# Attention with two full-height score products per tile in place of three, the maximum as an operand row, and f32 probabilities

**Trace summary.** One profiled execution on the slowest core, in us unless ns is written; L12 is line 12 of the kernel. 1 busy time (PEld: TensorE's weight loads), 2 busy tenths in 40 slices (PEclk: granted clock), 3 DMA queues, 4 the chain that ended last, 5 costly groups with the idle time before them and its releaser, 6 DMA issues. The chain is left out here.

```text
span 3053.9 us, 62177 instructions
## 1 busy us (share of the span) xinstructions
PE 2747.6 (90%) x19032; PEld 1664.2 (54%) x19032; DVE 2242.5 (73%) x3690; ACT 1860.5 (61%) x2969; POOL 1574.0 (52%) x1650
## 2 busy tenths in 40 slices
PE   6899999999999998548898998998989989999967
PEld 3466666666666665225555555555555555555543
DVE  3577777677776674449969879789698797896964
ACT  2599999999999994136535545455365454553531
POOL 2266666666666663107717447267175472671751
PEclk7799999999999999779999999999999999999978
DMA  3100000000000000222303213223033131231311
GB/s 77 59 17 21 21 16 21 16 21 21 16 21 16 21 27 1 21 83 98 124 24 127 86 58 106 62 86 117 27 123 100 54 111 62 86 107 37 111 39 42
DMA packets 166143, 174.17 MB, mean 57 GB/s; under 512 B 58256, under 2 KB 123792, under 8 KB 157904
## 3 DMA queue, kind: packets, MB, share of 16 engines
q1 hardware_dynamic: 166096, 173.59, 18.1%
HBM read 166.27 MB, written 7.27 MB: 57 GB/s over the span
## 5 line engine op out<-in xcount | busy, mean ns | idle before, releaser
L667 POOL TENSOR_TENSOR probs_l<-probs,probs_h 128x512 f16<-128x512 f32 x512 | 591.9, 1157 | 433.3 <-ACT probs_h L827 433.3
L868 DVE TENSOR_REDUCE neg_max<-bank 128x2 bf16<-128x512 f32 x512 | 339.8, 683 | 218.6 <-PE bank L706 214.7
L1098 PE MATMUL bank<-xT_hi,w_in_h 128*128 128x512 f16 x1152 | 447.8, 389 | 28.3 <-DVE conv L1399 28.3
L1098 PE MATMUL bank<-xT_lo,w_in_h 128*128 128x512 f16 x1152 | 446.6, 388 | 0.0
L1098 PE MATMUL bank<-xT_hi,w_in_l 128*128 128x512 f16 x1152 | 444.4, 386 | 0.0
L1399 DVE SCALAR_TENSOR_TENSOR conv<-bank,chan,conv 128x510 f32<-128x510 f32 (+2 forms) x480 | 351.2, 744 | 56.1 <-ACT conv L1264 27.5
L1425 DVE TENSOR_SCALAR acum_slot<-acum_slot,steps_slot 128x128 f32<-128x128 f32 x1024 | 367.9, 435 | 0.0
L827 ACT ACTIVATE probs_h<-probs 128x512 f16<-128x512 f32 x512 | 322.5, 630 | 25.8
L1573 POOL TENSOR_TENSOR g_t<-acum_slot,cb_diag 128x512 f32<-128x512 f32 x256 | 330.4, 1312 | 12.9 <-PE bank L1138 10.4
L1555 POOL COPY steps_slot<-steps 128x40 f32 (+1 forms) x64 | 13.9, 217 | 600.5 <-DVE xdt L1410 599.6
L822 ACT ACTIVATE probs<-bank 128x512 f32<-128x512 f32 x512 | 300.4, 587 | 5.0 <-POOL probs_l L667 1.1
(11 more groups left out here) (258 smaller groups left out, 6486.8 us busy)
## 6 DMA issues: line engine op xcount, KB each, us to landing
acum_slot<-acum_rows SPq DMA_DIRECT2D x64, 1024.0 KB, 4.9
in_raw<-_L_attn_b_in_proj_w_dram SPq DMA_DIRECT2D x128, 256.0 KB, 4.4
rope_raw<-in_L_attn_a_Wq_rope_dram SPq DMA_DIRECT2D x64, 256.0 KB, 2.9
out_raw<-L_attn_b_out_proj_w_dram SPq DMA_DIRECT2D x64, 256.0 KB, 4.8
grow_slot<-grow_rows SPq DMA_DIRECT2D x128, 128.0 KB, 5.0
in_raw_first<-_L_attn_b_in_proj_w_dram SPq DMA_DIRECT2D x16, 256.0 KB, 4.8
content_slot<-qc_rows SPq DMA_DIRECT2D x64, 48.0 KB
x_resid<-in_L_attn_a_x_dram SPq DMA_DIRECT2D x1, 2048.0 KB, 10.5
```

Of the source, the lines that this page charges most:

```text
L667: nc.gpsimd.tensor_tensor(probs_p[u][1][:, :, :].rearrange("p t q -> p (t q)"), probs[u % 2][:, :], probs_p[u][0][:, :, :].rearrange("p t ...
L868: nc.vector.tensor_reduce(neg_max[u % 4][:, :], s_bank[u % 2][:, :] .rearrange("p (t k) -> p t k", t=2), AX.X, ALU.max, negate=True).then_ ...
L1098: last = nc.tensor.matmul(b_proj[h][:, :], x, w, start=i == 0, stop=i == len(passes) - 1)
```

**Timings so far.**

| what | value |
|---|---|
| median of three runs | 3055.9 us |
| the profiled execution, its span | 3053.9 us |
| TensorE busy | 2747.6 us (90%) |
| VectorE busy | 2242.5 us (73%) |
| ScalarE busy | 1860.5 us (61%) |
| GpSimd busy | 1574.0 us (52%) |

**Reference program.**

```python
def _layernorm(x, axis=-1, eps=1e-05): ...

def attention(x, Wq_down, Wq_up, Wq_rope, Wkv_down, Wk_up, Wv_up, Wk_rope, Wo):   # x: (4, 256, 512)
    N_HEADS, HEAD_DIM, ROPE, LATENT = 128, 4, 64, 64
    c_q, c_kv = x @ Wq_down, x @ Wkv_down
    q_c = (c_q @ Wq_up).reshape(b, s, N_HEADS, HEAD_DIM)
    q_r = (x @ Wq_rope).reshape(b, s, N_HEADS, ROPE)
    k_c = (c_kv @ Wk_up).reshape(b, s, N_HEADS, HEAD_DIM)
    v_c = (c_kv @ Wv_up).reshape(b, s, N_HEADS, HEAD_DIM)
    k_r = x @ Wk_rope
    scores = (einsum('bqhd,bkhd->bhqk', q_c, k_c) + einsum('bqhd,bkd->bhqk', q_r, k_r)) / sqrt(HEAD_DIM + ROPE)
    out = einsum('bhqk,bkhd->bqhd', softmax(scores, axis=-1), v_c)
    return out.reshape(b, s, N_HEADS * HEAD_DIM) @ Wo

x = x + attention(_layernorm(x), ...)
x = x + ffn(_layernorm(x), ...)          # base product + bias + LoRA
x = x + state_space(_layernorm(x), ...)  # 8192 channels, 128 heads, chunks of 128
x = x + ffn(_layernorm(x), ...)
```

**Patch.** The content part of the score is no longer folded into the projection. A head's f16 content queries and content keys (three groups of four rows: high, low and the crossing parts) are stored to DRAM once, ahead of the walk, and loaded for each pair into rows 64 to 75 (or 0 to 11 for the other head) of the tiles `q_b`, `key_b` and `key_m`; the 64 other rows hold the rotary part. The rotary key stands twice in `key_a`, and `q_a` holds the high query rows above the low ones, so that one product of 128 rows gives two of the three split passes; the product of `key_b` and `q_b` gives the third, the content and the maximum. For the last, the four reduced maxima of a half are turned by a small product with the identity, copied to f16 by ScalarE, and placed by DMA into one row of `q_b`, against a row of constants in `key_b`. The exponential is written once, in f32, and the values are f32 too; the f16 parts of the probabilities and GpSimd's subtraction are gone. The walk is now by half pairs: the projection is three halves ahead, in pieces between the units, the maxima two halves ahead, and the placing of the maxima one half ahead.

```diff
-    PROB_BIAS = 10 * math.log(2.0)
...
-    key = [[sb(f"key{e}{p}", [P, TOK], F16) for p in "hl"] for e in range(2)]
...
-    vals = sb("vals", [P, TT, P, 10], F16)
+    ROW = 64.0
...
+    key_a = sb("key_hi", [P, TOK], F16)
+    key_b = sb("key_low", [P, 2, 2, TOK], F16)
+    key_m = sb("key_max", [P, 2, 2, TOK], F16)
+    q_a = sb("q_parts", [P, 2, 2, TOK], F16)
+    q_b = sb("q_mixed", [P, 2, 2, TOK], F16)
+    vals = sb("vals", [P, TT, P, 5])
...
+                    sp.sem_inc(s, LEAD)
+                for g in range(DC):
+                    sp.wait_ge(cont_lo, 4 * g + 4)
+                    for rows, parts, order in ((qc_rows, qc, (0, 1, 0)), (kc_rows, kc, (0, 0, 1))):
+                        for s, p in enumerate(order):
+                            sp.dma_start(rows.rearrange("(g h s v) t -> g s h v t", g=DC, s=3, v=4)[g, s],
+                                         parts[p][:, g, :]).then_inc(rows_stored if g else first_stored, 16)
...
+        def ahead(pr, k, h, by):
+            n = h + by
+            return pr + n // 2, (k + n // 2) % 2, n % 2
...
+                def load_q(pr, k, h):
+                    sp.wait_ge(st_ready, pr * 8 + 4 * h - 12 + LEAD)
+                    alone(sp, m.held)
                     for e in range(2):
-                        sp.dma_start(wk_k[k][12 * e:12 * e + 12, 64 * (1 - e):64 * (1 - e) + 64],
-                                     wk_rows[ds(pr * 24 + 12 * e, 12)]).then_inc(content_landed[k], 16)
-                with sp.Fori(0, PAIRS // 2 - 1) as i:
-                    for k in range(2):
-                        load(i * 2 + k, k)
-                        load_rope(i * 2 + k + 2, k)
-                for k in range(2):
-                    load(PAIRS - 2 + k, k)
+                        sp.dma_start(q_b[content_rows(e), k, e, h * HALF:(h + 1) * HALF],
+                                     qc_rows[ds(pr * 24 + 12 * e, 12), h * HALF:(h + 1) * HALF]
+                                     ).then_inc(qc_landed[k][h], 16)
+                def load_km(pr, k):
+                    sp.wait_ge(s_ready, pr * 8 - 8 + LEAD)
+                    alone(sp, m.held)
+                    for e in range(2):
+                        sp.dma_start(key_m[content_rows(e), k, e, :], kc_rows[ds(pr * 24 + 12 * e, 12)]
+                                     ).then_inc(km_landed[k], 16)
+                def load_kb(pr, k):
+                    sp.wait_ge(st_ready, pr * 8 - 8 + LEAD)
+                    alone(sp, m.held)
+                    for e in range(2):
+                        sp.dma_start(key_b[content_rows(e), k, e, :], kc_rows[ds(pr * 24 + 12 * e, 12)]
+                                     ).then_inc(kb_landed[k], 16)
...
+                def place_rows(pr, k, h):
+                    sp.wait_ge(row_taken, pr * 2 + h + 1 + LEAD)
+                    alone(sp, m.held)
+                    for e in range(2):
+                        sp.dma_start(q_b[max_row(e), k, e, h * HALF:(h + 1) * HALF], rows_k[k][h][4 * e:4 * e + 4, :]
+                                     ).then_inc(row_landed[k][h], 16)
+                def step(pr, k, near, far, behind):
+                    for h in range(2):
+                        if (near, far)[h]:
+                            load_q(*ahead(pr, k, h, 3))
+                        if h == 0 and far:
+                            load_km(pr + 2, k)
+                        if h == 0 and near:
+                            load_kb(pr + 1, 1 - k)
+                        if h == 0 or near:
+                            place_rows(*ahead(pr, k, h, 1))
+                        if h == 1 and far:
+                            load_rope_later(pr, k)
...
-                def add_parts(pr):
...
+                def keep_heads(pr):
+                    pool.wait_ge(t_out, pr + 1 + LEAD)
+                    alone(pool, m.held)
                     for h in range(2):
...
+                def project(pr, k, h, chunks):
...
+                    for c_ in chunks:
+                        if c_ == 0:
+                            if h == 0:
+                                pe.wait_ge(rope_split, pr + 1 + LEAD)
+                            pe.wait_ge(q_lo, pr * 4 + 2 * h - 2 + LEAD)
+                        passes = split_passes(rope[k][0][:, c_, :], rope[k][1][:, c_, :],
+                                              m.xh[:, c_, cols], m.xl[:, c_, cols])
+                        for i, (w, x) in enumerate(passes):
+                            last = nc.tensor.matmul(q_bank[h][:, :], w, x, start=c_ == 0 and i == 0,
+                                                    stop=c_ == DC - 1 and i == 2, skip_group_check=True)
+                        if c_ == DC - 1:
+                            last.then_inc(proj_done, 1)
...
+                def scores_for_max(pr, k, h, u):
+                    e, b = u // 2, u % 2
                     at = (2 * h + b) * 256
...
-                    pe.wait_ge(max_done, pr * 8 + u - 1 + CREDIT)
+                    if u == 0:
+                        pe.wait_ge(q_dup, pr * 4 + 2 * h + 2 + LEAD)
+                        pe.wait_ge(qc_landed[k][h], (pr - k) * 16 + 32)
+                        if h == 0:
+                            pe.wait_ge(km_landed[k], (pr - k) * 16 + 32)
+                    pe.wait_ge(max_done, pr * 8 + 4 * h + u - 1 + LEAD)
...
                         last = nc.tensor.matmul(s_bank[u % 2][:, t * 256:(t + 1) * 256],
-                                                q[k][e][0][:, at + t * P:at + (t + 1) * P],
-                                                key[e][0][:, at:at + 256], start=True, stop=True)
+                                                q_b[:, k, e, at + t * P:at + (t + 1) * P],
+                                                key_m[:, k, e, at:at + 256], start=True, stop=True)
                     last.then_inc(s_ready, 1)
...
+                def turn_max(pr, k, h, turned):
+                    pe.wait_ge(max_done, pr * 8 + 4 * h + 4 + LEAD)
+                    pe.wait_ge(t_out, turned + LEAD)
+                    pe.wait_ge(row_taken, pr * 2 + h + LEAD)
+                    nc.tensor.matmul(t_bank[0:8, 0:P], neg_max[h][:, :], m.identb[:, :], start=True, stop=True
+                                     ).then_inc(row_ready, 1)
+                def scores(pr, k, h, u):
+                    e, b = u // 2, u % 2
                     at = (2 * h + b) * 256
-                    pe.wait_ge(exp_done, pr * 8 + u - 1 + CREDIT)
+                    if u == 0:
+                        pe.wait_ge(q_lo, pr * 4 + 2 * h + 2 + LEAD)
+                        if h == 0:
...
+                            pe.wait_ge(kb_landed[k], (pr - k) * 16 + 32)
+                        pe.wait_ge(row_landed[k][h], (pr - k) * 16 + 32)
+                    pe.wait_ge(exp_done, pr * 8 + 4 * h + u - 1 + LEAD)
...
-                                                                q[k][e][0][:, at:at + 256],
-                                                                q[k][e][1][:, at:at + 256])):
-                            nc.tensor.matmul(st_bank[u % 2][:, t * 256:(t + 1) * 256], a, r,
...
-                        last = nc.tensor.matmul(bank[:, :, t * P:(t + 1) * P],
-                                                neg_max[u % 4][:, t:t + 1].to_broadcast([P, P]),
-                                                m.identb[:, :].unsqueeze(1).to_broadcast([P, 2, P]),
-                                                start=False, stop=t == 1, skip_group_check=True)
+                        to = st_bank[u % 2][:, t * 256:(t + 1) * 256]
+                        nc.tensor.matmul(to, key_a[:, ks], q_a[:, k, e, at:at + 256], start=True, stop=False)
+                        last = nc.tensor.matmul(to, key_b[:, k, e, ks], q_b[:, k, e, at:at + 256],
+                                                start=False, stop=True)
                     last.then_inc(st_ready, 1)
...
                 def values(pr, k, h):
...
-                    pe.wait_ge(pl_done, pr * 8 + 4 * h + 4 + CREDIT)
+                    pe.wait_ge(exp_done, pr * 8 + 4 * h + 4 + LEAD)
...
+                        for j in range(4):
+                            e, b = j // 2, j % 2
+                            last = nc.tensor.matmul(
+                                ot_bank[32 * j:32 * j + 5, h * 256:(h + 1) * 256],
+                                vals_k[k][:, 4 * h + 2 * b + kt, e, :],
+                                probs[4 * h + j][:, kt * 256:(kt + 1) * 256],
+                                start=kt == 0, stop=kt == 1, skip_group_check=True)
                     last.then_inc(vals_done, 1)
...
-                    pe.wait_ge(t_out, pr + CREDIT)
+                    pe.wait_ge(ot_out, pr + 1 + LEAD)
+                    pe.wait_ge(t_out, pr + LEAD)
+                    pe.wait_ge(row_taken, (2 * PAIRS if isinstance(pr, int) and pr > PAIRS - 3 else pr * 2 + 5) + LEAD)
                     for t in range(4):
```

(156 more changed lines are left out.)

325 lines of the change are left out of this document (120 added, 205 removed).

**Forecast.** TensorE was taken to bound the walk, its work falling from 15.7 to 12.7 us and a pair from 16.55 to 13.5 us. 64 x 3.05 = 195 us less and 12 more gave 2873 us, range 2840 to 2935.

**After the run.** Slower: a run takes 0.92% more time than it did.

The kernel after takes 3083.41 us, the median of four runs (3081.83 to 3084.01), against 3054.74 us for the kernel before on the same chip: a ratio of 1.0092, 95% interval 1.0078 to 1.0107. The change made the kernel slower by 0.9%, where 183 us less had been forecast. The profiled execution spans 3082.2 us.

What follows compares the result with a forecast made beforehand.

Steps and rivals of the forecast that it cites:

- The step that failed: In the walk, ScalarE loses eight copies and VectorE has about 11 us of work a pair, so neither takes over.
- the placed maxima: In the walk, turning, copying and placing them takes about 4 us, beside 4.1 to 4.5 us of other TensorE work.
- 0.8 us of gaps: In the walk, TensorE's gaps per pair beside 15.7 us of work before, taken to stay as before.
- f32 value products: In the walk, sixteen products, four side by side, should take 1.7 us a pair, 0.85 more than before.
- The two products that turn the maxima: In the walk, turning the maxima on TensorE was put at 0.1 us a pair.
- the strongest other way that was named: In the walk, f32 value products not overlapping take 6.9 us, a pair 18.7 us, the kernel 3205 us; no separate chance.
- the 0.06 given to slower: Whole kernel: chance 0.06 of ending slower, against 0.92 faster and 0.02 within 0.2%.
- stage ahead of the walk: Before the walk, writing twice the content and making eight more f32 products adds some 12 us.

Runs made afterwards that it cites:

- the pauses: Four or nine dependent 128x512 VectorE copies added ahead of the state-space block, here to the kernel before: 3057.27 us with four, 3058.76 us with nine.

**Why the prediction was wrong.**

The prediction said that TensorE bounds the walk, that its work for a pair of heads falls from 15.7 to 12.7 us and a pair from 16.55 to 13.5 us, and that the kernel would take 2873 us, 2840 to 2935. It took 3083.41 us, a ratio of 1.0092 to the kernel before.

**The main cause: one instruction stands last in VectorE's order.** A half step is the walk's work on one half of the tokens for a pair of heads. The projection is now three half steps ahead, and every second half step it begins a new pair, whose rotary weights must be in f16 parts by then. VectorE makes the low part of the weights as the last of its half step, behind two copies and two splits of queries and two maxima, which cannot begin before the last piece of the projection is through. In the trace TensorE has done its own half step, and then stands idle for 2.81 us in each pair until that instruction, which takes 0.69 us, is over. With the instruction moved behind the second maximum, into 0.91 us in which VectorE was idle, and ScalarE's part moved with it, the kernel took 2851.79 us in place of 3083.41 us, a pair 13.52 us in place of 17.02 us, and TensorE was busy for 200.00 of 200 us. Moving ScalarE's part alone left 3083.68 us; moving VectorE's alone by three instructions left a wait of 1.05 us, a pair of 14.65 us and 2923.83 us. Before the change VectorE made this split in the middle of a pair, for a projection that began in the next one, and TensorE never waited for it between 300 and 900 us. These runs show the main cause. The Trainium skill, page "TensorE: Matmul & The Clock Gate", section "Architectural detail: the array is 16× 32×32, not 1× 128×128", says that VectorE and ScalarE take their instructions strictly in the order issued. The trace agrees: in a half step of the kernel after ScalarE's part was ready at 607.61 us, and the split started only at 609.42 us, behind the instructions ahead of it.

**The step that failed** is the one that ruled out the other engines by their busy time: "ScalarE loses eight copies, and VectorE has about 11 us of work: neither takes over." The size was about right: VectorE was busy for 118 of 200 us, 10.0 us a pair. Such a sum answers whether VectorE can carry the load and not when each result comes. The prediction followed one chain between engines through the half step, the placed maxima, and called it the tight one; no wait for it is on the list of TensorE's waits between 300 and 900 us, neither in the kernel after nor in the one with the split moved forward. It did not follow the chain projection, query copy, query splits, maximum, weight split, next projection, which is 4.9 us long from the end of the last projection piece (about 605.2 us) to 610.11 us in the trace, with 2.25 us of other work on TensorE beside it.

**The wait cost more than itself.** The granted clock of the walk fell from 1.00 to 0.95: behind every second wait of 2.81 us the first six products start every 0.42 us in place of 0.22 us, at 1.2 in place of 2.4 GHz, about 1.3 us for two pairs. That makes about 0.65 of the 0.69 us a pair between 13.52 + 2.81 and 17.02. With the wait of 1.05 us the clock stayed at 1.00. The same page of the Trainium skill, section "HAM oscillation — how this bites in real kernels", describes a loop in which the wait between two bursts of products returns the array to half clock, so that each burst starts slowly; the trace agrees for every second wait, and not for each.

**TensorE's own time came out as forecast, in part by luck.** With the wait gone a pair took 13.52 us where 13.5 had been worked out, as 12.7 us of work and 0.8 us of gaps. But TensorE was then busy for 200.00 of 200 us, so there were no such gaps, and the work itself, counted from start to start, is 13.5 us. Two terms were too small. Each half's f32 value products take 0.98 us to the next start, 1.96 us a pair where 1.7 was said, and start about 0.1 us late behind the products ahead of them. The two products that turn the maxima take about 0.25 us each, 0.5 us a pair where 0.1 was said. Together these are about 0.8 us, the size of the gaps that were not there. The value products do overlap in their four groups of PSUM rows, so the strongest other way that was named, values one after another and 3205 us, did not happen. The kernel did end slower, by another cause, which the 0.06 given to slower had not allowed for. That the kernel with the split moved forward, at 2851.79 us, lies within the forecast range of 2840 to 2935 us rests on such balances too: its stage ahead of the walk is 13 us shorter, where 12 us more was said, and unchanged code behind it is 23 us longer, where nothing was said. Both are told next.

**The stage ahead of the walk had the wrong sign.** It was said to take 12 us more, without a working for that number, and took 12.9 us less: the first projection starts at 82.6 us in place of 95.5 us. The projections of the latents and the rotary key end 5.5 us sooner, as they need 48 products of 512 columns in place of 72. Most of the rest lies in the f32 products behind them, before, and after:

```profile
64.50:92.20 27.70, 27.64 (x32) 9.24 (x32) 11.61 (x15) 9.06 (x15) 0.00 (x0) 0.52 0.30 114
```

```profile
57.60:75.30 17.70, 17.12 (x48) 6.82 (x48) 14.71 (x22) 13.41 (x23) 0.00 (x0) 1.00 0.70 260
```

Each product makes two records here. The sixteen before took 27.7 us at a granted clock of 0.52; the twenty-four after took 17.7 us at 1.00. Before, most of the eight value products also waited for VectorE to split an earlier one, and the eight took 14.8 us; the f32 values need no split, and the eight took 7.3 us. The prediction counted the added products and stores, and not the projections and waits that went, nor the clock. Why the clock was low there before is not shown. This part is read from the two traces and no run isolates it.

**And 22.7 us came from unchanged code.** The state-space block and what follows took 1787.8 us in place of 1765.1 us, with the same 9520 products: TensorE was busy for 25 us more. It was at half clock for 193.8 us of this stretch in place of 150.6 us, which by estimate costs up to 21.6 us, so the lower clock is nearly all of the loss. Nine short copies on VectorE, added ahead of it, brought the stretch to 1769.7 us, with 151.8 us at half clock, and the kernel after from 3083.41 to 3068.49 us; four copies brought it to 1776.3 us. So the 28.3 us between the two profiled executions add up as 16.0 us in the walk, 22.7 us here and 2.5 us between the two, less the 12.9 us of the earlier start. The kernel with the split moved forward shows 1788.0 us here too. Its four runs took 2861.38 and 2861.61 us at mean granted clocks of 0.951 and 0.950, and 2838.56 and 2842.20 us at 0.961 and 0.959: the same kernel, some 20 us apart, with the clock. The time at half clock is thus not fixed even for one kernel. Why the kernel before stays at 1765 to 1766 us stays open; the pauses moved its stretch by 1.5 us at most.

**What to carry to other kernels.**

When a schedule is rebuilt so that one engine runs further ahead, write down for each of its inputs which instruction makes it, on which engine, and what stands ahead of it there; a sum of busy times says only that the load fits. An instruction that another engine needs at the start of the next step belongs ahead of work that is needed later in it, and an idle spot in the present trace says where. A forecast from the work of the engine that bounds the stage is the time that the change can reach, 13.52 us a pair here; what it reaches at first depends on that order. And a total that comes out right does not vouch for its terms: here 0.8 us of missing work stood against 0.8 us of gaps that were not there.

**What the runs showed of the hardware.**

With a gap of 2.81 us on TensorE in each pair of 17.02 us, the granted clock fell to half after every second gap (0.50 for six products, 0.95 over the walk); with a gap of 1.05 us in each pair of 14.65 us it stayed at 1.00. Code that no edit touched took from 1765.0 to 1789.1 us in nine kernels, at the same 9520 products, with 150.6 to 198.5 us of it at half clock. So a difference under 1% of a kernel like this one is not the edited part's until its stretch of the trace has been measured by itself.
